# State-space layer: the second product with B of every second unit on GpSimd

### Which function is being tuned?

```python
dt, Bm, C = jnp.split(xp, [DT_RANK, DT_RANK + D_STATE], axis=-1)
dt = jax.nn.softplus(dt @ dt_proj_w.T + dt_proj_b)
def step(h, ins):
    dt_t, B_t, C_t, x_t = ins
    dA = jnp.exp(dt_t[:, :, None] * A)
    h = dA * h + dt_t[:, :, None] * B_t[:, None, :] * x_t[:, :, None]
    y = jnp.einsum('bdn,bn->bd', h, C_t)
    return (h, y)
_, ys = lax.scan(step, h0, xs)
y = jnp.transpose(ys, (1, 0, 2)) + x * D
return y * silu(z) @ out_proj_w.T
```

### Which lines change?

In the units with an even number from 2 on, ScalarE copies the second tile of spread dt*x from PSUM to a new buffer `ub` (two of them, in turn), GpSimd multiplies the copy by `Bb` in SBUF, behind its product with C of the unit two before, and the second scan of VectorE reads its input there instead of in PSUM. VectorE then makes one product instead of two in these units. The buffer `ones_r` moves to memory that later stages use again.

```diff
@@ -187,6 +187,18 @@
 
 JOB, BANK, BEFORE = job_table()
 HRING, ARING = 4, 3
+
+
+def shared(k):
+
+    return k % 2 == 0 and k >= 2
+
+
+def by_pool(k):
+
+    return sum(shared(j) for j in range(k + 1))
+
+
 LOGEXP = "natural_log_exp_and_others"
 
 
@@ -232,7 +244,6 @@
 
         ps = ctx.enter_context(nc.psum_tensor("ps", [P, 8, 512], F32))
         idf = sb("idf", [P, P])
-        ones_r = sb("ones_r", [1, P])
         inw = sb("inw", [P, KD, 2 * INNER])
         cw = sb("cw", [P, KI, TAPS])
         cb = sb("cb", [P, KI])
@@ -246,6 +257,7 @@
         idb = sb("idb", [P, P], BF16, at=m0)
         mask_q = sb("mask_q", [P, P], BF16, at=m0)
         ones_s = sb("ones_s", [P, P], at=m0)
+        ones_r = sb("ones_r", [1, P], at=m0)
         lng = sb("lng", [P, 2, KD], at=m0)
         slot = sb("slot", [P, NT, TOPK], I32, at=m0)
         wt = sb("wt", [P, TOPK, NT], at=m0)
@@ -392,6 +404,7 @@
         hh = sb("hh", [P, HRING, 2, CH])
         Ch = sb("Ch", [P, 6, 2, CH])
         ob = sb("ob", [P, 2, CH])
+        ub = sb("ub", [P, 2, CH])
         xo = sb("xo", [P, TPC, D])
 
         s_phase = sem("s_phase")
@@ -435,7 +448,7 @@
         s_pick8, s_expA, s_wts, s_none = (sem(n) for n in ("s_pick8", "s_expA", "s_wts", "s_none"))
         s_jfull, s_jfree = sem("s_jfull"), sem("s_jfree")
         s_xs, s_zs, s_ln, s_poly, s_dt, s_dtx = (sem(n) for n in ("s_xs", "s_zs", "s_ln", "s_poly", "s_dt", "s_dtx"))
-        s_dtb, s_dxb, s_dA, s_Bu, s_h, s_hst, s_Ch, s_red, s_yz, s_sum = (sem(n) for n in ("s_dtb", "s_dxb", "s_dA", "s_Bu", "s_h", "s_hst", "s_Ch", "s_red", "s_yz", "s_sum"))
+        s_dtb, s_dxb, s_dA, s_Bu, s_ub, s_Bp, s_h, s_hst, s_Ch, s_red, s_yz, s_sum = (sem(n) for n in ("s_dtb", "s_dxb", "s_dA", "s_Bu", "s_ub", "s_Bp", "s_h", "s_hst", "s_Ch", "s_red", "s_yz", "s_sum"))
 
         block = ctx.enter_context(nc.Block())
 
@@ -844,6 +857,14 @@
                     po.link(pool.tensor_scalar(p, p, 1.0, 1.0, ALU.mult, ALU.add))
                     pool.tensor_tensor(p, p, t, ALU.mult).then_inc(s_poly, 1)
 
+            def drive_second(k):
+                n, par, d, i, hf = unit_of(k)
+                if k % UNITS < 2:
+                    pool.wait_ge(s_jfree, JOB["B", n] + 1)
+                pool.wait_ge(s_ub, by_pool(k))
+                b = ub[:, by_pool(k) % 2, :]
+                pool.tensor_tensor(b, b, Bb[:, par, :], ALU.mult).then_inc(s_Bp, 1)
+
             def add(n, a):
 
                 pool.wait_ge(s_jfree, JOB[f"o{a}", n] + 1)
@@ -868,6 +889,8 @@
                     pool.wait_ge(s_red, (k - 6) // 2 + 1)
                 pool.tensor_tensor(Ch[:, k % 6, :, :], hh[:, k % HRING, :, :], Cb[:, par:par + 1, :].broadcast_to([P, 2, CH]),
                                    ALU.mult).then_inc(s_Ch, 1)
+                if k + 2 < NC * UNITS and shared(k + 2):
+                    drive_second(k + 2)
                 if n == 0 and u in (0, 2, 4, 6, 8, 10):
                     series(0, 1 + u // 4, u // 2 % 2)
                 if n + 1 < NC and u in (23, 25, 27, 29):
@@ -1087,7 +1110,10 @@
 
                 act.wait_ge(s_jfull, JOB["BC"[w], m] + 1)
                 if m > 1:
-                    act.wait_ge((s_Bu, s_Ch)[w], (2, 1)[w] * UNITS * (m - 1))
+                    if w:
+                        act.wait_ge(s_Ch, UNITS * (m - 1))
+                    else:
+                        act.wait_ge(s_h, UNITS * (m - 1))
                 act.activation((Bb, Cb)[w][:, m % 2, :], ps[:, BANK["BC"[w], m], :], ACT.Copy).then_inc(s_jfree, 1)
 
             def take_z(m, d):
@@ -1112,6 +1138,13 @@
                 if k >= ARING:
                     act.wait_ge(s_h, k - ARING + 1)
                 act.activation(dA[:, k % ARING, :, :], ps[:, 0:2, :], ACT.Exp).then_inc(s_dA, 1)
+
+            def lift(k):
+
+                act.wait_ge(s_dxb, k + 1)
+                if by_pool(k) > 2:
+                    act.wait_ge(s_h, k - 3)
+                act.activation(ub[:, by_pool(k) % 2, :], ps[:, 3 + 2 * (k % 2), :], ACT.Copy).then_inc(s_ub, 1)
 
             for d in range(KI):
                 take_x(0, d)
@@ -1132,6 +1165,8 @@
             silu_z(0)
             for k in range(NC * UNITS):
                 n, u = divmod(k, UNITS)
+                if k + 2 < NC * UNITS and shared(k + 2):
+                    lift(k + 2)
                 if k + ARING < NC * UNITS:
                     decay(k + ARING)
                 if n and u in (15, 17):
@@ -1544,7 +1579,7 @@
                 if k % UNITS == 0:
                     dve.wait_ge(s_jfree, JOB["B", n] + 1)
                 dve.wait_ge(s_dxb, k + 1)
-                for a in range(2):
+                for a in range(1 if shared(k) else 2):
                     b = ps[:, 2 + 2 * (k % 2) + a, :]
                     dve.tensor_tensor(b, b, Bb[:, par, :], ALU.mult).then_inc(s_Bu, 1)
 
@@ -1557,9 +1592,13 @@
                         dve.wait_ge(s_Ch, k - HRING + 1)
                     if n % CPB:
                         dve.wait_ge(s_hst, (n - n // CPB - 1) * UNITS + k % UNITS + 1)
-                dve.wait_ge(s_Bu, 2 * k + a + 1)
+                if a and shared(k):
+                    dve.wait_ge(s_Bp, by_pool(k))
+                else:
+                    dve.wait_ge(s_Bu, 2 * k + a + 1 - by_pool(k - 1))
+                fed = ub[:, by_pool(k) % 2, :] if a and shared(k) else ps[:, 2 + 2 * (k % 2) + a, :]
                 start = hst[:, d * 4 + i, 2 * hf + a:2 * hf + a + 1] if n % CPB else 0.0
-                ins = dve.tensor_tensor_scan(hh[:, k % HRING, a, :], dA[:, k % ARING, a, :], ps[:, 2 + 2 * (k % 2) + a, :],
+                ins = dve.tensor_tensor_scan(hh[:, k % HRING, a, :], dA[:, k % ARING, a, :], fed,
                                              start, ALU.mult, ALU.add)
                 if a:
                     ins.then_inc(s_h, 1)
```

### Where does the old version spend its time?

One profiled execution on the slowest core, in us unless ns is written; L12 is line 12 of the kernel. 1 busy time (PEld: TensorE's weight loads), 2 busy tenths in 40 slices (PEclk: granted clock), 3 DMA queues, 4 the chain that ended last, 5 costly groups with the idle time before them and its releaser, 6 DMA issues.

```text
span 3610.1 us, 45272 instructions
## 1 busy us (share of the span) xinstructions
PE 3061.3 (85%) x14238; PEld 1394.7 (39%) x14275; DVE 2233.3 (62%) x3020; ACT 1395.1 (39%) x2300; POOL 1134.2 (31%) x1343
## 2 busy tenths in 40 slices
PE   6994798898888888699999978777888888988867
PEld 5661233223322322466666645542222222222212
DVE  3576776676676670212212235543998999998997
ACT  2340265565555557121222111114444445445332
POOL 1001022112122122000000032312776767677675
PEclk9995699899898899899999967767898998988978
DMA  5357213313214200301011032310000000000000
GB/s 182 125 185 125 103 25 59 50 25 66 43 25 66 44 21 19 116 31 32 31 31 32 31 108 99 113 50 24 1 12 18 6 12 18 6 12 12 12 0 18
DMA packets 178758, 179.39 MB, mean 50 GB/s; under 512 B 50651, under 2 KB 155368, under 8 KB 178576
## 3 DMA queue, kind: packets, MB, share of 16 engines
q1 hardware_dynamic: 172432, 160.38, 17.4%
q0 software_dynamic: 6144, 16.79, 1.3%
HBM read 103.33 MB, written 73.79 MB: 49 GB/s over the span
## 4 chain that ended last, share of the span: by engine, by line
PE 60%; DVE 20%; issue 9%; ACT 5%; DMA 2%; POOL 2%; SPq 1%; another core or an unknown queue 1%; POOLq 0%; ACTq 0%; DVEq 0%; PEldq 0%
PE ps L1596 56%; DVE hh L1562 8%; DVE mp L1335 5%; DVE ps L1549 3%; PE ps L1799 2%; POOL Ch L869 2%; DMA ks<-qk_parts 1%; ACT Pt L966 1%; DVE te L1534 1%; DVE tl L1535 1%; DVE dt L1536 1%; PE ps L1755 0%; SPq L515 0%; ACT dA L1114 0%
## 5 line engine op out<-in xcount | busy, mean ns | idle before, releaser
L1335 DVE TENSOR_REDUCE mp<-ps 128x1 f32<-128x1024 f32 (+7 forms) x768 | 669.7, 910 | 279.8 <-PE ps L1596 258.0
L966 ACT ACTIVATE Pt<-ps 128x512 f32<-128x512 f32 (+3 forms) x1280 | 612.2, 539 | 525.7 <-PE ps L1596 500.5
L869 POOL TENSOR_TENSOR Ch<-hh,Cb 128x1024 f32<-128x1024 f32 x256 | 603.4, 2357 | 83.1 <-DVE hh L1562 83.1
L1596 PE MATMUL ps<-ks,qs 96*128 96x512 bf16 (+3 forms) x1280 | 397.1, 383 | 125.3 <-DVE mp L1335 64.7
L1562 DVE TENSOR_TENSOR_SCAN hh<-dA,hst,ps 128x512 f32<-128x512 f32 x384 | 471.0, 1263 | 0.0
L1596 PE MATMUL ps<-dtx,pick 32*128 32x512 f32 x1024 | 327.4, 700 | 140.8 <-DVE hh L1562 140.3
L1114 ACT ACTIVATE dA<-ps 128x1024 f32<-128x1024 f32 x256 | 261.9, 1023 | 443.3 <-PE ps L1596 443.0
L1596 PE MATMUL ps<-qs,ks 99*128 99x512 bf16 (+3 forms) x1280 | 413.9, 370 | 18.8 <-ACT Pt L966 18.4
L750 POOL TENSOR_SCALAR_AFFINE_SELECT Pt<-Pt 128x128 f32<-128x128 f32 x512 | 147.7, 294 | 886.3 <-ACT Pt L966 875.8
L1596 PE MATMUL ps<-dt,WA 32*128 32x512 f32 x1024 | 329.4, 722 | 34.9 <-ACT dA L1114 34.8
L1549 DVE TENSOR_TENSOR ps<-ps,Bb 128x512 f32<-128x512 f32 x512 | 326.4, 683 | 44.6 <-PE ps L1596 44.4
(11 more groups left out here) (301 smaller groups left out, 3976.7 us busy)
## 6 DMA issues: line engine op xcount, KB each, us to landing
W<-in_L_ffn_w SPq DMA_DIRECT2D x16, 1024.0 KB, 11.9
qk_parts<-q SPq DMA_DIRECT2D x32, 384.0 KB, 2.9
qs<-qk_parts SPq DMA_DIRECT2D x96, 128.0 KB, 6.6
ks<-qk_parts SPq DMA_DIRECT2D x96, 128.0 KB, 9.3
expert_in<-zero SPq DMA_DIRECT2D x9, 1024.0 KB, 11.2
xg<-expert_in SPq DMA_DIRECT2D x72, 128.0 KB, 2.0
expert_out<-yb SPq DMA_DIRECT2D x72, 128.0 KB, 1.7
X<-in_L_attn_x SPq DMA_DIRECT2D x4, 1024.0 KB, 9.7
```

Source lines behind the costliest of these rows:

```text
L869: pool.tensor_tensor(Ch[:, k % 6, :, :], hh[:, k % HRING, :, :], Cb[:, par:par + 1, :].broadcast_to([P, 2, CH]), ALU.mult).then_inc(s_Ch, 1)
L966: act.activation(Pt[:, n % PRING, q0:CH], ps[:, 4 + n % SRING, q0:CH], ACT.Exp, scale=SCALE).then_inc(s_exp, 1)
L1335: dve.tensor_reduce(mp[:, qc, h, t % TPC, k0 // 1024:k0 // 1024 + 1], slot[:, 0:n], AX.X, ALU.max).then_inc(s_free, 1)
L1596: return pe.matmul(o, lhsT, rhs, start=start, stop=stop, **kw)
```

### What were the times without the change?

| | |
|---|---|
| median of 3 runs | 3609.72 us (3608.08 to 3610.97) |
| profiled execution, its own time | 3612.15 us |
| span of that profile | 3610.1 us |
| first and last scan products with C | 2507.7 and 3590.7 us |
| busy from 2650 to 3450 us (800 us) | PE 686.0, VectorE 743.1, ScalarE 355.2, GpSimd 556.1 us |
| largest line of the chain that ended last | PE ps L1596, 56% of the span |

### What did the forecast say?

The prediction took VectorE, 93% busy, to set the pace of the state-space stage's last 1,090 us. 75 us saved less some 20 us of lag left about 55 us, giving 3556 us, range 3530 to 3588.

### Did it help?

Run time went up by 4.5%.

The kernel became slower: 3771.8 us (median of 8 runs, 3768.6 to 3776.8) against 3610.8 us of the kernel before in the same job, a ratio of 1.0446 (95% interval 1.0435 to 1.0458), 161 us more.

What follows compares the result with a forecast made beforehand.

Steps and rivals of the forecast that it cites:

- The scan that reads SBUF was taken to cost the same: VectorE's second scan in the 127 shared units: reading the driven input from SBUF should cost the same.
- The new product was taken to cost GpSimd's time alone: State-space stage: GpSimd gets 127 products of 1.27 us, 161 us, using up its slack and equalling VectorE's 6.5 us a pair.
- About 20 us were set aside for GpSimd's lag and late copies: Where GpSimd also makes the series, or table loads delay ScalarE's copy: 2 to 3 us lost per chunk, some 20 us.
- 75 us were to be saved on VectorE: State-space stage: one product with B leaves VectorE in 127 of 256 units, each freeing 0.59 us of pace, 75 us.
- The strongest way to slower: Late passes through ScalarE and GpSimd: 0.8 us wait per shared unit, 100 us against 75 saved, about 3635 us; slower 0.08.

### Why was the prediction wrong?

The forecast was 55 us faster, 3556 us, and 161 us slower came out.

- **The scan that reads SBUF was taken to cost the same.** This step failed, and it is the main cause. With an input in SBUF beside `dA`, the scan has two SBUF inputs, and it takes turns with GpSimd's products, which read SBUF: the mean of the 96 such scans with a start value went from 1.27 to 2.50 us, and a scan ended 1.08 us after the product with C that was running at its start. With everything else of the change in place and only this input back in PSUM, the kernel took 3693.5 instead of 3771.8 us; against the kernel before in each job that is 75 of the 161 us. In the kernel before, reading this input from a constant SBUF tile, with nothing else moved, made it 37 us slower.
- **The new product was taken to cost GpSimd's time alone.** It also holds up VectorE's other instructions. The four instructions of the step sizes rose from 98.3 to 152.8 us. Most of that is `tl` (22.8 to 57.8 us), which reads two SBUF tiles: 20 of its 32 instructions began inside the new product and took 1.67 to 1.78 us, 8 inside a product with C and took 2.74 to 2.76 us, where 0.73 to 0.76 us was their time before. The 12 us of `te` are not the new product's: `te` rose by 13 us with VectorE's product merely dropped. When the product was replaced, with the scan reading PSUM, by a fill of the same length that reads nothing, the kernel went from 3693.5 to 3662.1 us; against the kernel before in each job that is 30 us.
- **About 20 us were set aside for GpSimd's lag and late copies.** The term was right in kind and much too small. ScalarE's copy and the hand-over, with almost no work on GpSimd, cost 35 us over the kernel that merely drops the product; keeping GpSimd busy for 1.30 us in each of the 127 units, with a fill that reads nothing, cost another 33 us. The step sizes have 12 us of these (118.8 to 131.1 us), as `tl` ran into a later product with C more often.
- **75 us were to be saved on VectorE.** With the product simply dropped the kernel gained 12 us. The product's 0.59 us of pace were not all free: the scan must now wait for the one product directly ahead of it, so 0.37 us a unit remain, 47 us in all. Of these, waits for TensorE (78.3 to 107.7 us) and a longer first step-size instruction (32.6 to 45.6 us) took most, by the trace. That VectorE set the pace held only with TensorE close behind.
- **The strongest way to slower was named as late hand-overs, 0.8 us in each shared unit.** The direction came true, at a stated chance of 0.08, but the mechanism was the smaller part: VectorE waited for the new product 19 times, 53 us in all, and not 0.8 us in each of 127 units.

From the kernel that drops the product to the kernel after, the 173 us split into 35 for the hand-over, 33 for GpSimd's occupation, 30 for its reading of SBUF and 75 for the scan's second SBUF input. So some 105 of the 173 us come from VectorE and GpSimd taking turns in SBUF. Each part is uncertain by up to 10 us, and the split follows the order in which the parts were added; another order would shift some of it.

A sign stood in the trace before. `te`, the first instruction of the step sizes and of one shape, took between 0.40 and 1.82 us, with a wait ahead of only one of the 32:

```profile
L1534 DVE TENSOR_SCALAR te<-te x32: 400/1118/1817, 2492.6 to 3498.3; 128x512 int32<-128x512 f32 x32
```

By the trace, 24 of the 32 started inside a product with C and ended 0.28 us after it; the other 8 took 0.40 to 0.43 us. But `te` reads a single SBUF tile, so a second SBUF input is not all that makes an instruction take turns; in the kernel whose new product was replaced by a fill, one `te` began beside the fill, took 1.57 us and ended 0.28 us after it. What sets `te` apart was not tried. The Trainium skill, page "Perfetto Trace Analysis", section "Optimizing Scalar/DVE Operations", warns that moving work between GpSimd and VectorE might not help, as they share a read port; the runs agree: the kernel became 161 us slower.

### What carries over to other kernels?

Before an operand moves from PSUM to SBUF, count the SBUF inputs of each VectorE instruction that reads it: a second one made the instruction take turns with GpSimd's products and series steps, which read SBUF, and then it cost the rest of that instruction, here up to 2.2 us on a 1.27 us scan. Few SBUF inputs are no proof of the contrary: `te` has one and took turns as well. Price an offload by dropping the work altogether first: if that wins 12 us, no hand-over that costs more can pay. Look in the trace before for an instruction of one shape whose time spreads, as that of `te` did from 0.40 to 1.82 us: here it was already taking turns with another engine.

### What did the hardware show that was not expected?

The order of two nearly simultaneous starts is not the order of the records. In the kernel after, a scan whose start value lies in SBUF lost to a product that began after it:

```profile
3309.82 0.19 POOL L884 COPY hst<-hh 128x2 f32<-128x2 f32 x1
3309.92 3.48 DVE L1601 TENSOR_TENSOR_SCAN hh<-dA,hst,ub 128x512 f32<-128x512 f32 x1 [3.92 <-POOL ub L866]
3309.96 2.36 POOL L890 TENSOR_TENSOR Ch<-hh,Cb 128x1024 f32<-128x1024 f32 x1
```

The product began 0.04 us later, ran its usual 2.36 us, and the scan ended 1.08 us behind it. That happened in 12 of the 96 scans with such a start value, 3.47 to 3.49 us each; in 16 more the product had begun up to 0.01 us ahead of the scan, which took 3.43 to 3.45 us. Scans that start from a constant kept their 1.22 us in 14 cases like the 12, and the product took 3.3 us instead of 2.36. In one more such case GpSimd waited with a series step:

```profile
2514.45 1.23 DVE L1601 TENSOR_TENSOR_SCAN hh<-dA,ub 128x512 f32<-128x512 f32 x1 [2.69 <-POOL ub L866]
...
2514.50 1.59 POOL L853 TENSOR_SCALAR dtx<-te 128x512 f32<-128x512 f32 x1
```

That series step alone took 0.62 us in the kernel before. That the scan reads its start value first, and so comes late to the shared access, fits these rows. Another reading fits too: in the 12, the 16 and the 14 cases alike, GpSimd's short copy into `hst` was still running when the scan began, and only the scans that lost read their start value from `hst`. Neither was tried.

A fill by GpSimd goes by the number of elements, not of bytes: 1,440 one-byte elements a row took 1.30 us, 1,024 of four bytes 0.95 us.
